# Diagonal mask multiplies moved from VectorE to GpSimd, and GpSimd's weight loads set between batches

## The edit

The mask multiplies go from VectorE's order of work into GpSimd's. GpSimd takes the masks of a batch in each batch, and issues the loads of wqk, wv and Wo at the last batch of a pair, behind that batch's masks. The first two loads of the attention part keep their place. On VectorE the function mask, its wait for the mask table and its calls are gone; TensorE's and ScalarE's orders stay.

```diff
-                for p in range(1, NP):
-                    gpsimd.wait_ge(fill_full, kq_ready(p - 1))
-                    gpsimd.dma_start(out=wqk[:], in_=d["wqk"][p]).then_inc(wqk_landed, 16)
-                    if p in (1, 3):
-                        duo = (p + 3) // 2
-                        gpsimd.wait_ge(fill_full, 1 + UNIT["v", duo - 2, NT - 1])
-                        gpsimd.dma_start(out=wv[duo % 2][:], in_=d["wv"][duo]).then_inc(wv_landed[duo % 2], 16)
-                gpsimd.wait_ge(fill_full, kq_ready(NP - 1))
-                gpsimd.dma_start(out=wo, in_=wo_rows).then_inc(wo_landed, 16)
+                def mask(k):
+                    for _, _, _, c0, m in masks_of(k):
+                        part = ex[k % 4][:].rearrange("p (hd c) -> p hd c", hd=2)[:, :, c0:c0 + 128]
+                        gpsimd.wait_ge(exp_done, k + 1)
+                        gpsimd.tensor_tensor(part, part,
+                                             masks[:, m * 128:(m + 1) * 128].unsqueeze(1).broadcast_to([128, 2, 128]),
+                                             ALU.mult).then_inc(masked, 1)
+
+                gpsimd.wait_ge(masks_landed, 16)
+                gpsimd.wait_ge(ones_set, 4)
+                gpsimd.wait_ge(fill_full, kq_ready(0))
+                gpsimd.dma_start(out=wqk[:], in_=d["wqk"][1]).then_inc(wqk_landed, 16)
+                gpsimd.wait_ge(fill_full, 1 + UNIT["v", 0, NT - 1])
+                gpsimd.dma_start(out=wv[0][:], in_=d["wv"][2]).then_inc(wv_landed[0], 16)
+                for b in range(NBATCH):
+                    for k in (2 * b - 2, 2 * b - 1):
+                        if k >= 0:
+                            mask(k)
+                    p = b // PB
+                    if b % PB == PB - 1 and p < NP - 2:
+                        gpsimd.wait_ge(fill_full, kq_ready(p + 1))
+                        gpsimd.dma_start(out=wqk[:], in_=d["wqk"][p + 2]).then_inc(wqk_landed, 16)
+                        if p == 1:
+                            gpsimd.wait_ge(fill_full, 1 + UNIT["v", 1, NT - 1])
+                            gpsimd.dma_start(out=wv[1][:], in_=d["wv"][3]).then_inc(wv_landed[1], 16)
+                    if b % PB == PB - 1 and p == NP - 2:
+                        gpsimd.wait_ge(fill_full, kq_ready(NP - 1))
+                        gpsimd.dma_start(out=wo, in_=wo_rows).then_inc(wo_landed, 16)
+                for k in (NSTEP - 2, NSTEP - 1):
+                    mask(k)
...
-                def mask(k):
-                    for _, _, _, c0, m in masks_of(k):
-                        part = ex[k % 4][:].rearrange("p (hd c) -> p hd c", hd=2)[:, :, c0:c0 + 128]
-                        vector.wait_ge(exp_done, k + 1)
-                        vector.tensor_tensor(part, part,
-                                             masks[:, m * 128:(m + 1) * 128].unsqueeze(1).broadcast_to([128, 2, 128]),
-                                             ALU.mult).then_inc(masked, 1)
-
                 def block_out(blk, k):
                     vector.wait_ge(av_done, k + 1)
                     if blk >= 1:
@@ -811,12 +824,9 @@
                     for unit, half in piece:
                         if half != 0:
                             fill(unit)
-                vector.wait_ge(masks_landed, 16)
                 scaled = 0
                 for b in range(NBATCH):
                     steps = [k for k in (2 * b - 2, 2 * b - 1) if k >= 0]
-                    for k in steps:
-                        mask(k)
                     for k in (2 * b - 8, 2 * b - 7):
                         if k >= 0 and is_last(k) and scaled <= block_of(k):
                             block_scaled(block_of(k))
@@ -836,8 +846,6 @@
                                 block_scaled(scaled)
                                 scaled += 1
                             block_out(block_of(k), k)
-                for k in (NSTEP - 2, NSTEP - 1):
-                    mask(k)
                 while scaled < NP * NJ - 1:
                     block_scaled(scaled)
                     scaled += 1
```

## What the kernel has to compute

```python
xn = _layernorm(x)                                   # x: (4, 4096, 1024)
q, k = heads(xn @ Wq) + pos, heads(xn @ Wk) + pos    # 16 heads of 64
v = heads(xn @ Wv)
scores = where(causal, q @ k.T * 1024 ** -0.5, -max)
s = heads_back(softmax(scores) @ v) @ Wo
g = silu(ffn(xn, w_gate, w_up, w_down))              # hidden size 3072
return x + s * g
```

## The kernel as it stood

| what | value |
|---|---|
| time, median of 3 runs | 1451.86 us |
| the profiled execution | 1451.93 us, span 1450.4 us |
| TensorE busy | 1325.1 us, 91% of the span |
| ScalarE busy | 765.4 us, 53% |
| VectorE busy | 640.4 us, 44% |
| GpSimd busy | 32.1 us, 2% |
| chain that ended last | TensorE 82%, ScalarE 6%, VectorE 6% |
| TensorE waits for the masks (its value products) | 8.4 us in 18 waits, the longest 0.8 us |
| load of Wo: issue, first matmul that reads it | at 1309.23 and 1338.89 |

### Its profile

One profiled execution on the slowest core, in us unless ns is written; L12 is line 12 of the kernel. 1 busy time (PEld: TensorE's weight loads), 2 busy tenths in 40 slices (PEclk: granted clock), 3 DMA queues, 4 the chain that ended last, 5 costly groups with the idle time before them and its releaser, 6 DMA issues.

```text
span 1450.4 us, 22597 instructions; the slowest of 8 cores (1448.5 to 1450.4 us)
## 1 busy us (share of the span) xinstructions
PE 1325.1 (91%) x7264; PEld 604.9 (42%) x7264; DVE 640.4 (44%) x1376; ACT 765.4 (53%) x837; POOL 32.1 (2%) x54
## 2 busy tenths in 40 slices
PE   3589999999999999899999999999999999887997
PEld 2244444444444444454444444443444444332333
DVE  5535464554311112554454454444543544433545
ACT  2232332322111110038787787787787878888672
POOL 0000000000000002000000000000000000000000
PEclk9789999999999999999999999999999999999999
DMA  9304332315233342010000100000000000007884
GB/s 248 104 1 73 95 81 59 88 30 88 44 73 74 94 95 59 5 26 1 15 2 1 25 6 1 16 1 1 16 1 16 1 1 16 1 1 175 202 237 141
DMA packets 31245, 80.22 MB, mean 55 GB/s; under 512 B 3744, under 2 KB 3872, under 8 KB 31008
## 3 DMA queue, kind: packets, MB, share of 16 engines
q0 software_dynamic: 7520, 28.31, 11.7%
q1 hardware_dynamic: 23040, 50.34, 11.6%
q10 hardware_dynamic: 576, 0.13, 0.0%
HBM read 90.31 MB, written 16.78 MB: 74 GB/s over the span
## 4 chain that ended last, share of the span: by engine, by line
PE 82%; ACT 6%; DVE 6%; issue 5%; DMA 1%; DVEq 0%; ACTq 0%
PE sc L443 16%; PE av L541 14%; PE pf L485 10%; PE sc L520 9%; PE sc L467 8%; PE av L443 8%; PE pf L493 8%; PE pf L507 4%; ACT ex L644 4%; PE av L467 4%; DVE avs L798 1%; PE pf L500 1%; DVE vv L746 1%; DMA ones_s<-ones 1%; ACT xn L588 1%
## 5 line engine op out<-in xcount | busy, mean ns | idle before, releaser
L644 ACT ACTIVATE ex<-sc,bias 128x1024 bf16<-128x1024 f32 x544 | 578.2, 1111 | 216.5 <-PE sc L520 214.8
L541 PE MATMUL av<-ex,vv 128*128 128x512 bf16 (+3 forms) x1280 | 284.3, 348 | 20.3 <-DVE avs L798 10.6
L443 PE MATMUL sc<-xn,wgu 128*128 128x512 bf16 x1024 | 231.7, 384 | 4.0 <-ACT xn L588 4.0
L520 PE MATMUL sc<-qq,kk 64*128 64x512 bf16 (+3 forms) x1280 | 184.0, 350 | 27.5 <-ACT ex L644 24.3
L485 PE MATMUL pf<-xn,wqk_s 128*128 128x512 bf16 x768 | 194.5, 381 | 15.6 <-DVE vv L746 15.5
L541 PEld LDWEIGHTS av<-ex,vv 128*128 128x128 bf16 x1280 | 118.1, 98 | 146.5 <-issue 43.5
L443 PEld LDWEIGHTS sc<-xn,wgu 128*128 128x128 bf16 x1024 | 100.5, 99 | 125.6 <-issue 10.8
L493 PE MATMUL pf<-wv,xn 128*128 128x256 bf16 x1024 | 131.8, 273 | 5.6 <-DVE vv L746 5.6
L520 PEld LDWEIGHTS sc<-qq,kk 64*128 64x128 bf16 x1280 | 55.4, 93 | 165.3 <-issue 154.8
L443 PE MATMUL av<-xn,wgu 128*128 128x512 bf16 x512 | 118.3, 385 | 1.2 <-ACT xn L588 1.2
L467 PE MATMUL sc<-h,wd 128*128 128x512 bf16 x528 | 115.8, 379 | 0.0
(11 more groups left out here) (62 smaller groups left out, 826.4 us busy)
## 6 DMA issues: line engine op xcount, KB each, us to landing
wgu<-wgu POOLq DMA_DIRECT2D x24, 512.0 KB, 5.6
xo<-x_own SPq DMA_DIRECT2D x16, 512.0 KB, 18.6
xr<-x_oth SPq DMA_DIRECT2D x16, 512.0 KB, 5.1
g_spill<-ag SPq DMA_DIRECT2D x32, 256.0 KB, 2.4
gs<-g_spill SPq DMA_DIRECT2D x32, 256.0 KB, 6.9
xs<-x_t SPq DMA_DIRECT2D x32, 256.0 KB, 7.6
out_t<-os SPq DMA_DIRECT2D x32, 256.0 KB, 5.4
wd<-wd POOLq DMA_DIRECT2D x8, 768.0 KB, 9.0
```

Source lines behind the costliest of these rows:

```text
L443: mm = tensor.matmul(dst, wgu[hc % 4][:, first + ec * 128:first + (ec + 1) * 128], xn_group(q)[:, ec, :], start=(ec == 0), stop=(ec == EC ...
L520: mm = tensor.matmul(sc[k % 2][:, hd * 512 + c0:hd * 512 + c0 + w], kk[p % 2][hd * 64:(hd + 1) * 64, slot * 128:(slot + 1) * 128], qq[p % ...
L541: mm = tensor.matmul(av[hd][:, q0:q0 + w], vv[p % 4][:, slot, hd * 64:hd * 64 + 128], ex[k % 4][:, hd * 512 + c0:hd * 512 + c0 + w], start ...
L644: scalar.activation(ex[k % 4][:], sc[k % 2][:], AF.Exp, scale=SM, bias=bias[:, NJ * p + j:NJ * p + j + 1]).then_inc(exp_done, 1)
```

## Measured

New time over old: 1.0232, so slower.

The changed kernel is slower: the ratio to the kernel before is 1.0232, with a 95% interval of 1.0201 to 1.0262, or about 34 us. The median of its four runs is 1487.84 us (1482.06 to 1539.52) against 1452.22 us for four runs of the kernel before. Executions in which the cores of a die ran at a lower clock than the others, as in the highest of these four, are in no ratio of this document. The profiled execution is the fastest, 1482.06 us, with a span of 1480.1 us against 1450.4 us.

A forecast was written before the change was run, and what follows sets the result against it. TensorE was taken to set the end, busy 91% of the span. Stalls for wqk (17 and 1 us), Wo (2) and slower masks (4), together +24, less about 8 returned, gave +16 us: 1468 us, range 1457 to 1480.

The forecast's parts named there:

- The late load: At pair starts, wqk loads issued behind masks of steps 64 and 65 stall TensorE: five times 3.4 us, the sixth about 1.
- the sum: Over the whole kernel: +24 us of stalls and slower masks, less about 8 us returned, giving +16 us.
- The 8 us to be returned by freeing VectorE: TensorE's 18 waits for VectorE's masks, 8.4 us in all, were claimed to return about 8 us.
- the 4 us lost to slower masks: Slower masks where four fall in one batch, above all without projection work between, were claimed to add about 4 us.
- the estimate of 0.68: One mask on GpSimd, three streams over 256 elements at 0.89 ns per element: at most about 0.68 us.
- The late load of Wo: Wo's load, issued about 6 us later than at 1309.23, passes its first use by up to 3.6 us: 2 counted.

## Review

### Why the prediction was wrong: direction and cause right, half the size missing

The change cost 34 us (ratio 1.0232), where 16 us were forecast, 1468 us with 1480 as the upper bound. The main cause is the place of the wqk loads. They stood in GpSimd's program behind the masks of a pair's last steps, so a load went out only when these were done, 6.4 us before the matmul that wants it instead of 12.9 us. With the masks left on VectorE and only those loads held back as late, the kernel was already 27 us slower (ratio 1.0186). With the masks on GpSimd and all loads early it was as fast as before (0.9998).

- **The late load was seen, and its wait was sized well.** Forecast were five stalls of about 3.4 us and one of about 1 us, 18 us in all. Measured: 18.2 to 21.4 us of waiting over the cores, 20.7 us in the profiled one, from 0.84 us for the sixth to 4.65 us.
- **The step that failed is the sum, which priced a stall as waiting alone.** After each long stall TensorE ran at half clock for up to 6 us: from 737 to 744 us the granted clock was 0.55, and four matmuls took 1.86 us instead of 1.04. With those loads alone held back, TensorE waited 19.4 us for them and its busy time, for the same instructions, rose by 9.6 us, half as much again; the forecast had 18 us for the whole, and it was 27. In the changed kernel the busy time rose by 13.4 us, which takes in the slow stretch at the load of Wo. That the clock falls because of the pause was shown by filling it: with nine matmuls of no use in each long stall, which cut a pause from 4.65 to 2.37 us, the clock stayed at 1.00 around all five, and the ratio fell from 1.0232 to 1.0171, although the load landed no sooner. The Trainium skill's page "TensorE: Matmul & The Clock Gate", section "What's actually happening", says that the throttled clock is the default and activity releases it; this case's trace agrees, with 0.55 behind the idle stretch and 1.00 where it was filled. The trace of the kernel before had a hint in its last pair: behind a wait of 2.64 us for VectorE, four products took 1.89 us instead of 1.04 (timeline of the kernel before: start us, length us, engine, line):

```profile
1328.47 1.01 PE L541 MATMUL av<-ex,vv 128*128 128x512 bf16 x2 [2.64 <-DVE avs L798]
...
1330.38 1.89 PE L541 MATMUL av<-ex,vv 128*128 128x512 bf16 x4
```

- **The 8 us to be returned by freeing VectorE and the 4 us lost to slower masks, together a gain of 4 us, came to nothing.** With masks on GpSimd and all loads early the ratio was 0.9998, with an interval of 0.9987 to 1.0009. The value products waited 8.4 us for masks and 1.3 us for exponentials before, 5.0 and 4.4 us in that kernel: the sum stays, 9.7 and 9.4 us. A mask took 680 ns on GpSimd, as the estimate of 0.68 had it. Only the two terms together were measured; no run shows what each is worth alone.
- **The late load of Wo was given 2 us, for a wait at its first use, and cost about 7.** With the wqk loads early, moving the Wo load forward as well took the ratio from 1.0051 to 0.9998. In the slowest core of the profiled execution before that move 3.3 us went to waiting for Wo, and TensorE was busy 4.3 us longer (1330.6 against 1326.3 us in the same core after it). A second core waited 0.4 us for Wo and the others not at all, yet five of these seven ended 2 to 6 us later than with Wo early, at a granted clock of 0.90. The late issue had held up masks for 0.95 us where no projection work covers them, and half clock followed in six of the eight cores.

The parts add up: 27 us for wqk and about 7 us for Wo make the 34 us, and within the few us that the ratios leave open nothing remains for the masks. Of the 18 us that the forecast lacked, about 9 are at the wqk loads, 5 at Wo and 4 are the gain that did not come.

### What to carry to other kernels

Before work is given to an idle engine, look at the transfers that it starts and how much lead each had, here 12.9 us for a landing of 5.4 us: behind GpSimd's new work the lead was 6.4 us. Put the issue where its condition comes true, not at a round place in the loop; here two slot numbers, 30 and 31 in place of 33, were the whole loss. A stall of TensorE of some microseconds is to be priced with the slow matmuls behind it: here 19.4 us of waiting for wqk brought 9.6 us of slower work.

### What the runs showed of the hardware that was not expected

- A pause of 0.84 us, the sixth stall, left the clock alone (four matmuls in 1.02 us behind it); pauses of 3.5 to 4.7 us were followed by matmuls at half rate, at once or, in one stall, after the first four, and for a longer or a shorter time: from 737.69 to about 743 us at one stall, from 945.48 to about 948 us at another. The cores of that execution ended 4.5 us apart (1475.6 to 1480.1 us) at granted clocks of 0.977 to 0.981.
- GpSimd's masks and VectorE's squares of K, both with two inputs in SBUF, slowed where they met: a square took 426 ns at most before and up to 935 ns after (one of 0.91 us began at 1258.66, while masks ran from 1257.99 to 1259.29), and a mask took from 656 to 1120 ns.

The Trainium skill's page "SBUF — State Buffer", section "Who interferes with whom", says that a VectorE instruction with two SBUF inputs contends with a GpSimd instruction that reads SBUF; the trace agrees, with 935 against 426 ns. No run shows a cost of it: with all loads early a square still took up to 935 ns, at a ratio of 0.9998.
